# Turning the context tiles of a cross-attention loop by DMA instead of TensorE, with two PSUM banks for the maxima

**Profiler page.** The page is one execution under the profiler, slowest core; times in us unless marked ns, Lnnn a source line. Parts: engine busy times, 40 slices in busy tenths (PEclk is TensorE's granted clock), DMA queues, the critical chain, the costliest instruction groups (busy, mean ns, idle before and its releaser), DMA issues. The chain is left out here.

```text
span 1608.4 us, 40756 instructions
## 1 busy us (share of the span) xinstructions
PE 1406.3 (87%) x16750; PEld 1062.4 (66%) x16750; DVE 1020.6 (63%) x2380; ACT 791.0 (49%) x1508; POOL 273.8 (17%) x400
## 2 busy tenths in 40 slices
PE   6999999958967878799999999999999978975798
PEld 5888878825645744477777676777777535665697
DVE  6666666535758658676766667676743235667964
ACT  5676666614426427355555555555554234434621
POOL 3223232212420010021111212121200021301000
PEclk9999999977979989899999999999999999996999
DMA  4114111010225301000001000000001320035500
GB/s 136 49 49 153 54 54 39 7 27 21 95 80 184 115 1 32 1 19 16 19 16 33 11 24 19 16 19 16 2 1 29 129 53 14 14 105 161 168 2 15
DMA packets 55953, 80.25 MB, mean 50 GB/s; under 512 B 9320, under 2 KB 37420, under 8 KB 55772
## 3 DMA queue, kind: packets, MB, share of 16 engines
q1 hardware_dynamic: 55772, 77.65, 15.9%
HBM read 71.86 MB, written 0.52 MB: 45 GB/s over the span
## 5 line engine op out<-in xcount | busy, mean ns | idle before, releaser
L2928 ACT ACTIVATE y<-l1x_psS_loop 128x512 f32<-128x512 f32 (+1 forms) x208 | 124.1, 597 | 234.5 <-PE l1x_psS_loop L2877 226.7
L2895 PE MATMUL l1x_psO_loop<-l1x_ch,l1x_el 128*128 128x193 f16 (+1 forms) x832 | 205.8, 247 | 0.0
L2891 PE MATMUL l1x_psO_loop<-l1x_ch,l1x_eh 128*128 128x193 f16 (+1 forms) x832 | 205.8, 247 | 0.0
L2893 PE MATMUL l1x_psO_loop<-l1x_cl,l1x_eh 128*128 128x192 f16 (+1 forms) x832 | 205.1, 246 | 0.0
L2978 DVE TENSOR_TENSOR l1x_el<-y,l1x_eh 128x512 f16<-128x512 f32 (+1 forms) x208 | 141.0, 680 | 69.7 <-ACT l1x_eh L2929 67.8
L2971 DVE TENSOR_REDUCE l1x_tops<-l1x_psM_loop 128x4 f32<-128x512 f32 (+1 forms) x182 | 122.0, 671 | 95.7 <-PE l1x_psM_loop L2855 95.7
L2877 PE MATMUL l1x_psS_loop<-l1x_qAh,region 128*128 128x512 f16 (+1 forms) x416 | 125.6, 384 | 3.8 <-DVEq L3024 1.7
L2929 ACT ACTIVATE l1x_eh<-l1x_psS_loop 128x512 f16<-128x512 f32 (+1 forms) x208 | 123.1, 592 | 0.0
L691 ACT ACTIVATE l0x_e<-l0x_psS,l0x_rn 128x1024 f32<-128x1024 f32 x104 | 110.6, 1110 | 11.8 <-PE l0x_psS L562 9.5
L2855 PE MATMUL l1x_psM_loop<-region,l1x_qAh 128*128 128x128 f16 (+1 forms) x728 | 98.2, 217 | 16.9 <-DVE l1x_tops L2971 16.9
L2605 POOL TENSOR_SCALAR l1x_rstd<-l1x_aggr 128x1 f32<-128x1 f32 x91 | 30.8, 338 | 458.5 <-DVE l1x_aggr L2595 458.1
(11 more groups left out here) (512 smaller groups left out, 4015.3 us busy)
## 6 DMA issues: line engine op xcount, KB each, us to landing
region<-in_c_l_experts SPq DMA_DIRECT2D x32, 512.0 KB, 4.8
region<-in_c_l_experts SPq DMA_DIRECT2D x36, 384.0 KB, 4.2
region<-in_c_ctx SPq DMA_DIRECT2D x8, 672.0 KB, 4.5
l0x_cA<-in_c_ctxT SPq DMA_DIRECT2D x24, 192.0 KB, 2.5
l0x_cB<-in_c_ctxT SPq DMA_DIRECT2D x48, 96.0 KB, 2.6
region<-in_c_ctx SPq DMA_DIRECT2D x8, 576.0 KB, 4.2
l0x_cA<-in_c_ctxT SPq DMA_DIRECT2D x8, 256.0 KB, 2.9
l0x_cB<-in_c_ctxT SPq DMA_DIRECT2D x16, 128.0 KB, 3.6
```

The source lines that it names most:

```text
L2891: pe.matmul(psO[:, o:o + VW], eh[0:keys, e, cols], ch[0:keys, s, n, 0:VW], start=first, stop=False, skip_group_check=True)
L2893: pe.matmul(psO[:, o + 1:o + VW], eh[0:keys, e, cols], cl[0:keys, s, n, :], start=False, stop=False, skip_group_check=True)
L2895: ins = pe.matmul(psO[:, o:o + VW], el[0:keys, e, cols], ch[0:keys, s, n, 0:VW], start=False, stop=(n == KT - 1), skip_group_check=True)
L2928: act.activation(e32[0:keys, c, :], ps, ACT.Exp)
```

**Timings so far.**

| what | before |
|---|---|
| time, median of 3 | 1615.05 us (1612.65 to 1615.44) |
| profiled execution: its time, its span | 1610.26 us, 1608.4 us |
| TensorE matmuls busy | 1406.3 us (87%) |
| TensorE weight loads busy | 1062.4 us (66%) |
| VectorE busy | 1020.6 us (63%) |
| ScalarE busy | 791.0 us (49%) |
| GpSimd busy | 273.8 us (17%) |

**Computes.**

```python
def _L1_xattn_ref(x, context, g_x, b_x, g_c, b_c, Wq, Wk, Wv, Wo):
    DIM, CTX_DIM, H, DH = 256, 192, 16, 64
    B, N, _ = x.shape
    M = context.shape[1]
    xn = layer_norm(x, g_x, b_x)
    cn = layer_norm(context, g_c, b_c)
    q = (xn @ Wq).reshape(B, N, H, DH).transpose(0, 2, 1, 3)
    k = (cn @ Wk).reshape(B, M, H, DH).transpose(0, 2, 1, 3)
    v = (cn @ Wv).reshape(B, M, H, DH).transpose(0, 2, 1, 3)
    sim = jnp.einsum('bhid,bhjd->bhij', q, k) * scale
    attn = jax.nn.softmax(sim, axis=-1)
    out = jnp.einsum('bhij,bhjd->bhid', attn, v)
    out = out.transpose(0, 2, 1, 3).reshape(B, N, INNER)
    return out @ Wo
```

**Patch.** Inside the loop, the three turning matmuls and ScalarE's copy of 384 columns go. The float16 halves lie side by side in one tensor (c16), and one transposing DMA, issued from SyncE's queue, writes a tile's three 128-column blocks into ct; before it is issued the second-last one has landed. ScalarE still copies one block from ct to c5. The block order in ct becomes high, second high with its low, low. The next batch's tiles are spread over 9 steps, not 10, and a tile's maxima come four steps after its first work, not three. The PSUM bank of the turning goes to the maxima, which now alternate between two banks. The loads of the context after next are issued from the same queue, among the transposing DMAs. The part ahead of the loop still turns the first batch on TensorE.

```diff
...
     def free(self, name, turn=0):
 
         if self.banks > 1:
-            return max(self.names.index(name) + 2 - self.banks, 1)
+            return max(turn * len(self.names) + self.names.index(name) + 2 - self.banks, 1)
         return turn * len(self.names) + (self.names.index(name) + 1)
...
-        return [m for m in range(KT) if m * 10 // KT == k]
-
-
-
-    t_jobs = lambda n: [f"t{m}" for m in tiles(n - 2)]
-    m_jobs = lambda n: [f"m{m}.{c}" for m in tiles(n - 3) for c in range(2)]
-    t_names = [j for n in range(KT) for j in t_jobs(n)] + ["sh1"]
-    m_names = [j for n in range(KT) for j in m_jobs(n)] + ["sh0"]
+        return [m for m in range(KT) if m * 9 // KT == k]
+
+
+
+
+    m_jobs = lambda n: [f"m{m}.{c}" for m in tiles(n - 4) for c in range(2)]
+    m_names = [j for n in range(KT) for j in m_jobs(n)] + ["sh0", "sh1"]
+
+    ONE = 15
+    HI = ONE + 1
+    LO = ONE + VW
...
-        ch, cl = lsb("ch", [P, 2, KT, VW + CB], F16), lsb("cl", [P, 2, KT, CD], F16)
+
+        c16 = lsb("c16", [P, 2, KT, LO + CB + CD], F16)
+        ch, cl = c16[:, :, :, 0:LO + CB], c16[:, :, :, LO + CB:LO + CB + CD]
         ct, c5 = ready.ct, ready.c5
...
-            bT = Bank(one_bank(bank("psT")), sem("T_filled_loop"), sem("T_taken_loop"), t_names)
-            bM = Bank(one_bank(bank("psM")), sem("M_filled_loop"), sem("M_taken_loop"), m_names)
+            bM = Bank(one_bank(bank("psM", 2)), sem("M_filled_loop"), sem("M_taken_loop"), m_names, 2)
+
+            turned = [sem(f"turned{k}") for k in range(2)]
+            TURNS = 16
+
+            def turned_tile(eng, n):
+                if n >= 0:
+                    eng.wait_ge(turned[n % 2], TURNS * (n // 2 + 1))
+
+            copied = Count(sem("copied"), KT)
...
-                for b in range(B - 2):
-                    sp.wait_ge(c_lo.sem, c_lo.at(b, KT + SPLIT - 1))
-                    load_context(sp, b + 2, 0)
-                    sp.wait_ge(c_lo.sem, c_lo.at(b, KT + KT - 1))
-                    load_context(sp, b + 2, 1)
+                def turn_tile(j, slot, m):
+                    nth = (j - 1) * KT + m
+                    turned_tile(sp, nth - 2)
+                    sp.wait_ge(c_lo.sem, c_lo.at(j, m))
+                    sp.dma_start(ct[:, slot, m, :].rearrange("p (c k) -> p c k", k=P), c16[:, slot, m, HI:HI + 3 * P],
+                                 transpose=True).then_inc(turned[nth % 2], 16)
+
+                for b in range(B - 1):
+                    for m in range(KT):
+                        turn_tile(b + 1, (b + 1) % 2, m)
+                        if b + 2 < B and m in (SPLIT - 1, KT - 1):
+                            load_context(sp, b + 2, 0 if m < KT - 1 else 1)
...
 
-                    kind = job[0]
-                    ps = (bT if kind == "t" else bM).bank(job)
-                    if kind == "t":
-                        m = int(job[1:])
-                        pe.wait_ge(c_lo.sem, c_lo.at(j, m))
-                        pe.wait_ge(bT.taken, bT.free(job, turn))
-                        pe.matmul(ps[:, 0:P], ch[:, slot, m, 1:1 + P], core.ident16[:, :], start=True, stop=True)
-                        pe.matmul(ps[:, P:2 * P], cl[:, slot, m, 0:P], core.ident16[:, :], start=True, stop=True)
-                        pe.matmul(ps[:, 2 * P:3 * P], ch[:, slot, m, 1 + P:1 + P + 2 * CB], core.ident16[:, :],
-                                  start=True, stop=True).then_inc(bT.filled, 1)
-                    elif kind == "m":
-                        m, c = [int(v) for v in job[1:].split(".")]
-                        keys = P if m < KT - 1 else TAIL
-                        pe.wait_ge(bT.taken, bT.left(f"t{m}", turn))
-                        pe.wait_ge(bM.taken, bM.free(job, turn))
-                        for g in range(4):
-                            cols = slice((4 * c + g) * P, (4 * c + g + 1) * P)
-                            for i, (q, x) in enumerate(((qAh, 0), (qSB, 2))):
-                                ins = pe.matmul(ps[:, g * P:g * P + keys], q[:, j, cols], ct[:, slot, m, x * P:x * P + keys],
-                                                start=(i == 0), stop=(i == 1))
-                        ins.then_inc(bM.filled, 1)
+                    m, c = [int(v) for v in job[1:].split(".")]
+                    ps, keys = bM.bank(job), P if m < KT - 1 else TAIL
+                    turned_tile(pe, turn * KT + m)
+                    pe.wait_ge(bM.taken, bM.free(job, turn))
+                    for g in range(4):
+                        cols = slice((4 * c + g) * P, (4 * c + g + 1) * P)
+                        for i, (q, x) in enumerate(((qAh, 0), (qSB, 1))):
+                            ins = pe.matmul(ps[:, g * P:g * P + keys], q[:, j, cols], ct[:, slot, m, x * P:x * P + keys],
+                                            start=(i == 0), stop=(i == 1))
+                    ins.then_inc(bM.filled, 1)
 
                 def spread_shift(j, turn):
                     pe.wait_ge(shifted.sem, shifted.at(j, 0))
-                    for c, bank in enumerate((bM, bT)):
-                        ps = bank.bank(f"sh{c}")
-                        pe.wait_ge(bank.taken, bank.free(f"sh{c}", turn))
+                    for c in range(2):
+                        ps = bM.bank(f"sh{c}")
+                        pe.wait_ge(bM.taken, bM.free(f"sh{c}", turn))
                         for g in range(4):
                             ins = pe.matmul(ps[0:DH + 1, g * P:(g + 1) * P], shift[:, 4 * c + g, :], core.ident16[:, :],
                                             start=True, stop=True)
-                        ins.then_inc(bank.filled, 1)
+                        ins.then_inc(bM.filled, 1)
 
                 def score(n, c, b, s):
...
                     if n == 0 and c == 0:
-                        pe.wait_ge(bM.taken, bM.left("sh0", b, 1))
-                        pe.wait_ge(bT.taken, bT.left("sh1", b, 1))
+                        if b:
+                            pe.wait_ge(bM.taken, bM.left("sh1", b, 1))
+                            pe.wait_ge(copied.sem, copied.at(b - 1, KT - 1))
                     pe.wait_ge(exped.sem, exped.at(b, u - 2))
-                    passes = ((ct, 0, qAh, P), (ct, P, qAh, P), (ct, 0, qAl, P), (ct, 2 * P, qSB, P), (c5, 0, q5, DH + 1))
+                    passes = ((ct, 0, qAh, P), (ct, 2 * P, qAh, P), (ct, 0, qAl, P), (ct, P, qSB, P), (c5, 0, q5, DH + 1))
                     for i, (x, k, q, rows) in enumerate(passes):
...
                 def body(b, j, slot, turn, more):
                     s = 1 - slot
                     for n in range(KT):
-                        ms, ts = (m_jobs(n), t_jobs(n)) if more else ([], [])
+                        ms = m_jobs(n) if more else []
                         work = [(score, n, 0), (score, n, 1)] + ([(weigh, n - 1, 0), (weigh, n - 1, 1)] if n else [])
-                        for k in range(max(len(work), len(ms), len(ts))):
+                        for k in range(max(len(work), len(ms))):
                             if k < len(ms):
                                 side(ms[k], b, j, slot, turn)
                             if k < len(work):
                                 what, tile, c = work[k]
                                 what(tile, c, b, s)
-                            if k < len(ts):
-                                side(ts[k], b, j, slot, turn)
                     weigh(KT - 1, 0, b, s)
...
-                def take(job, b, j, slot, turn):
-                    act.wait_ge(bT.filled, bT.full(job, turn))
-                    ps, m = bT.bank(job), int(job[1:])
-                    act.activation(ct[:, slot, m, :], ps[:, 0:3 * P], ACT.Copy)
-                    act.activation(c5[0:CB, slot, m, :], ps[0:CB, 2 * P:3 * P], ACT.Copy).then_inc(bT.taken, 1)
-
                 def body(b, j, slot, turn, more):
                     s = 1 - slot
                     act.wait_ge(weighed.sem, weighed.at(b, -1))
                     for n in range(KT):
-                        ts = t_jobs(n) if more else []
-                        for k in range(max(2, len(ts))):
-                            if k < 2:
-                                exp(n, k, b, s)
-                            if k < len(ts):
-                                take(ts[k], b, j, slot, turn)
+                        for c in range(2):
+                            exp(n, c, b, s)
+                            if c == 0:
+                                for m in (tiles(n - 4) if more else []):
+                                    turned_tile(act, turn * KT + m)
+                                    act.activation(c5[0:CB, slot, m, :], ct[0:CB, slot, m, P:2 * P], ACT.Copy)\
+                                        .then_inc(copied.sem, 1)
                         for m in tiles(n - 1) if more else []:
                             act.wait_ge(zeroed.sem, zeroed.at(j, m))
-                            act.activation(ch[:, slot, m, 1:VW], raw[:, m, :], ACT.Copy).then_inc(c_hi.sem, 1)
```

(36 more changed lines are left out.)

**Outcome.** Run time went down by 3.1%.

| | before | after |
|---|---|---|
| time, median | 1614.18 us (1612.65 to 1615.44) | 1565.04 us (1561.66 to 1567.17) |
| ratio, 95% interval | | 0.9694 [0.9673, 0.9715] |
| profiled span | 1608.4 us | 1561.7 us |
| loop: first score to last weighing, profiled | 570.3 us | 523.3 us |

The kernel is 49 us faster; the forecast was 1583 us with a range down to 1570 us. The loop accounts for 47.0 us, all of the 46.7 us by which the profiled span is shorter.

A forecast was written before the change was run, and what follows sets the result against it. TensorE was taken to bound the loop, stopping only for the next batch's side jobs. Turning matmuls 15.5 us plus waits 17 us gave 32.5 us, from 1615 to about 1583 us, range 1570 to 1604 us.

The forecast's parts named there:

- Three turning matmuls a tile cost 0.17 us, 91 tiles 15.5 us, all on the path.: On TensorE in the loop: removing three turning matmuls a tile, 0.17 us each tile, gains 15.5 us over 91 tiles.
- The waits are 6.6 us at the turning and 16.9 us at the maxima, 23.5 us together.: TensorE's loop stops: 6.6 us for ScalarE to empty the turning's bank, 16.9 us for VectorE's last reduction, 23.5 us together.
- Of these, 17 us are gained, because VectorE, still in order behind the normalising, makes some come back elsewhere.: Of TensorE's 23.5 us of waits 17 us counted as gained; some stops expected back elsewhere, VectorE working in order behind normalising.
- ScalarE's copies were off the path.: The ScalarE copies removed from the loop were off the path; no gain was counted for them.
- A transposing DMA of 2 to 6 us stays hidden.: An added 96 KB transposing DMA a tile stays hidden at 2 to 6 us, since maxima come two steps behind the split.
- The other side: the DMA's pace sets the loop.: Slower case: transposing DMAs at 6.0 us a tile take 546 us instead of 493, ending near 1668 us; chance of slower 0.11.

**Why the prediction was wrong in size and right in direction.**

The kernel became faster because the preparation of the next batch no longer holds TensorE anywhere in the second cross attention's loop. Its three parts, each measured with one change of its own, are: the second PSUM bank for the maxima, that is a second buffer for TensorE's results, and the largest part, 25.6 us (with one bank again the changed kernel took 1590.65 instead of 1565.04 us); the turning's matmuls, 13.7 us (as extra work put back they made it 1578.72 us; 15.2 us in the loop of the trace); and the stops at the turning's single bank, 10.0 us (with the second turning of a step moved behind the weighing the kernel before took 1603.58 instead of 1613.58 us). Together 49.3 us, against 49 us measured.

- *Three turning matmuls a tile cost 0.17 us, 91 tiles 15.5 us, all on the path.* Right, for the reason given: TensorE was idle for only 25.6 of the loop's 570.3 us, and as extra work the matmuls lengthened the profiled loop by 15.2 us. This term was read from the starts, 0.056 us a matmul, and not from the durations (0.22 us each, four times that), and needed no correction.
- *The waits are 6.6 us at the turning and 16.9 us at the maxima, 23.5 us together.* Too low by a quarter, and one of the two failed steps. These came from the profile's idle column, which begins at a matmul's drawn end. By the starts (the distance between two matmuls' starts, less the usual distance of such a pair) the same stops cost 10.0 and 20.4 us. The kernel in which only the turning's stops went gained 10.0 us, so for these the starts are right; with one bank again the changed kernel's loop grew by 26.5 us, where the idle column showed 16.5 us of waits for the bank and the starts 25.4 us of stops, long and short.
- *Of these, 17 us are gained, because VectorE, still in order behind the normalising, makes some come back elsewhere.* Wrong, the other failed step. Nothing came back: TensorE's idle time in the loop fell to 1.9 us of 523.3 and no stop ahead of a maxima job is left. VectorE is busy for 369 of the 523 us; it was late for single jobs, not short of time. One bank more lets TensorE run a job ahead of it, and that absorbs the lateness. The discount was put on without a row that showed a new wait. The term given as 17 us is 30.4 us by the starts; the difference of 13.4 us alone carries the forecast from 1583 us to just below its range, which ended at 1570 us. Of the 3 us that then remain, an estimated 1.4 us is the clock, which at the loop's start stayed at 1.2 GHz some 3 us longer in the kernel before; the rest lies within the scatter of the runs.
- *ScalarE's copies were off the path.* Right: put back as extra work, 91 copies that took 47.4 us, they left the time at 1564.51 us.
- *A transposing DMA of 2 to 6 us stays hidden.* Right: 2.4 us in the median, 6.2 at most, no wait for it on TensorE. Even with the maxima three steps behind instead of four, TensorE waited for it three times, 0.9 us in all, and the kernel took 1567.74 us, within the noise of the changed one.
- *The other side: the DMA's pace sets the loop.* It did not; the queue needs 1.18 us to issue one, and they came at a mean pace of one in 4.9 us (440.5 us between the first and the last of 91).

The second bank's gain hangs on the DMA: the loop before used eight PSUM banks (2 for scores, 4 for outputs, 1 for the turning, 1 for the maxima), the loop after uses eight as well, and it was the turning's bank that the maxima got. The DMA with one bank for the maxima gave 23 us (1613.58 to 1590.65 us), less than half of the whole. That the sum of the three single measurements matches the whole so closely is partly luck: each median stands for runs that lie 2 to 6 us apart, and the 25.6 us were measured in the new schedule, which has more steps with two tiles and short stops that the old one had not. In the old schedule the maxima's stops cost 20.4 us by the starts; with 10.0 and 15.2 us this makes 45.6 of the 47.0 us by which the loop became shorter. Two banks for the maxima with the turning left on TensorE were not tried, so no run shows what the bank alone is worth in the kernel before.

The Trainium skill, Perfetto Trace Analysis, section Matmuls, says that independent groups of matmuls should rotate through different PSUM banks, so that emptying one overlaps the matmuls of the next. The measured 25.6 us for the second bank agree with it.

**What to carry to other kernels.**

Where matmuls overlap, read a stop as the distance between two starts less the usual distance of the same neighbours; the idle column leaves out the overlap, here 7 us of 30, and short stops altogether. Do not discount a gain for waits that might come back unless a row names the resource that would bring them: here VectorE, busy for 71% of the loop but late for single jobs, needed one buffer more ahead of it, not less work. Moving the side job off the engine that bounds the loop was worth its starts plus its waits plus what its buffer could do elsewhere; the buffer was the largest part.

**What the runs showed of the hardware.**

A transposing DMA from SBUF to SBUF of 128 x 384 float16 (96 KB) landed 2.4 us after its issue, about as soon as this program's ordinary 96 KB loads from HBM (2.6 us), while one issue held the queue for 1.18 us. The packets of the hardware queue (count, MB, share of the time of 16 DMA engines) rise from 55,772 to 93,628, that is 416 for each transposed tile. The first two lines are of before and after:

```profile
q1 hardware_dynamic: 55772, 77.65, 15.9%
...
q1 hardware_dynamic: 93628, 86.61, 19.2%
...
l0x_cB<-in_c_ctxT SPq DMA_DIRECT2D x48, 96.0 KB, 2.6
```

The Trainium skill, Advanced Engine Details and Errata, section X-Bar Transpose (TRN2), says that transposing DMAs are as fast as regular ones; by the time to landing the trace agrees. By the time of the packets it does not: the shares of the two spans, 1608.4 and 1561.7 us, differ by an estimated 7.8 us of DMA engine time for each transposed 96 KB, where the queue's packets before took 5.2 us for as much. How far one queue could go beyond one tile in 4.9 us was not tried. Context loads of 672 KB beside them landed after 4.9 us instead of 4.5 us before.
